# Attention on one core: PV products of two pairs in a row behind the scores and transposes of both, with six P^T buffers

### What is the reference?

```python
def attend(q, k, v, null_k, null_v, bias, mask):    # per batch element, 16 heads of q, one of k and v
    scores = q @ concat(null_k, k).T + bias          # 512 x (1 + 512) per head, masked
    p = softmax(scores, axis=-1)
    return p @ concat(null_v, v)                     # 512 x 64 per head
```

### Which lines change?

TensorE's loop issues no products at even steps and those of two pairs, p - 5 and p - 4, at odd steps. The SBUF buffers of P^T go from four to six, and the waits for a free buffer follow.

```diff
--- before.py
+++ after.py
@@ -657,6 +657,7 @@
     NG = HP * QT
     NP = NG * B
     ROUND = QT * B
+    PT = 6
     with ExitStack() as stack:
         m = Memory(nc, stack, f"att{l}")
         if cosine:
@@ -665,7 +666,7 @@
             bias = [[[m.sb(f"bias{n}{hh}{q}", [P, P * (q + 1)]) for q in range(QT)] for hh in range(2)] for n in range(2)]
         sc = [c.h[:, QT * n:QT * (n + 1), :].rearrange("p t d -> p (t d)").rearrange("p (h s) -> p h s", h=2) for n in range(4)]
         pr = [m.sb(f"pr{n}", [P, 2, S]) for n in range(4)]
-        pt = [m.sb(f"pt{n}", [P, 2 * S]) for n in range(4)]
+        pt = [m.sb(f"pt{n}", [P, 2 * S]) for n in range(PT)]
         nmax, rsum, rinv = (m.sb(x, [P, B, QT, H]) for x in ("nmax", "rsum", "rinv"))
         rexp = m.sb("rexp", [P, B, 2, DH])
         rb_sb = m.sb("rb_sb", [P, B, P])
@@ -700,7 +701,7 @@
         def pt_and_turned(p):
 
             blocks = 2 * (steps[p][1] + 1)
-            return pt[p % 4][:, 0:P * blocks].rearrange("p (c n s) -> p c n s", n=2, s=DH), turned_tile(turn_of(p), blocks)
+            return pt[p % PT][:, 0:P * blocks].rearrange("p (c n s) -> p c n s", n=2, s=DH), turned_tile(turn_of(p), blocks)
 
         def group_ap(tile, G):
 
@@ -777,8 +778,8 @@
             def take_pt(p):
                 e = turn_of(p)
                 dve.wait_ge(turned, 2 * (e + 1))
-                if p >= 4:
-                    dve.wait_ge(pv_done, p - 3)
+                if p >= PT:
+                    dve.wait_ge(pv_done, p - PT + 1)
                 nc.vector.tensor_copy(*pt_and_turned(p)).then_inc(t_copied[e % 2], 1)
 
             def invert(G):
@@ -825,8 +826,8 @@
             def take_pt(p):
                 e = turn_of(p)
                 a.wait_ge(turned, 2 * (e + 1))
-                if p >= 4:
-                    a.wait_ge(pv_done, p - 3)
+                if p >= PT:
+                    a.wait_ge(pv_done, p - PT + 1)
                 nc.scalar.activation(*pt_and_turned(p), ACT.Copy).then_inc(t_copied[e % 2], 1)
 
             def take_rb(G):
@@ -897,7 +898,7 @@
                 for kb in range(q + 1):
                     for hh in range(2):
                         last = nc.tensor.matmul(o_ps[DH * hh:DH * (hh + 1), p % B, :], c.v[:, QT * b + kb, :],
-                                                pt[p % 4][:, P * ((q + 1) * hh + kb):P * ((q + 1) * hh + kb + 1)], start=(kb == 0), stop=(kb == q))
+                                                pt[p % PT][:, P * ((q + 1) * hh + kb):P * ((q + 1) * hh + kb + 1)], start=(kb == 0), stop=(kb == q))
                 last.then_inc(pv_done, 1)
 
             scores(0)
@@ -909,7 +910,8 @@
                     turn(p - 1)
                 if p % B == 2 and p > B:
                     turn_sums(p // B - 1)
-                if p >= 4:
+                if p >= 5 and p % 2:
+                    values(p - 5)
                     values(p - 4)
 
 
```

### What did one profiled run look like?

How to read it: one execution, slowest core, us unless ns; L and a number is a source line. 1 busy time by engine, 2 the same in 40 slices (tenths; PEclk the granted TensorE clock), 3 DMA queues, 4 the chain that set the end, 5 groups by cost and what they waited for, 6 DMA issues and landing times. The chain is left out here.

```text
span 2643.7 us, 46415 instructions
## 1 busy us (share of the span) xinstructions
PE 2086.2 (79%) x16286; PEld 1474.1 (56%) x16287; DVE 1094.3 (41%) x3083; ACT 957.4 (36%) x2531; POOL 674.9 (26%) x1062
## 2 busy tenths in 40 slices
PE   2989998787999893799758843966799989459990
PEld 2557775654777563476545632863467766326660
DVE  5368882265888421010034322016478871211112
ACT  0268881055887400111111310213577760012220
POOL 1112211275111114300145253026711111330005
PEclk8999999998999995899958975987899999679995
DMA  2021106000000002223222341430000000621113
GB/s 72 17 61 42 42 22 221 6 14 17 18 18 18 20 0 94 74 95 110 75 71 80 107 147 54 159 123 14 12 22 18 18 20 1 215 67 44 46 36 102
DMA packets 105965, 158.31 MB, mean 60 GB/s; under 512 B 14586, under 2 KB 74896, under 8 KB 105772
## 3 DMA queue, kind: packets, MB, share of 16 engines
q1 hardware_dynamic: 89196, 112.77, 13.3%
q0 software_dynamic: 16576, 42.99, 4.8%
HBM read 120.53 MB, written 47.27 MB: 63 GB/s over the span
## 5 line engine op out<-in xcount | busy, mean ns | idle before, releaser
L818 ACT ACTIVATE att_pr<-all_h,att_nmax 128x128 f32<-128x128 f32 (+3 forms) x768 | 424.0, 555 | 91.9 <-DVE att_nmax L774 90.8
L774 DVE CUSTOM_DVE_ANT_0 all_h<-att_s_ps,att_bias,mem_nsn 128x128 f32<-128x128 f32 (+3 forms) x768 | 390.8, 547 | 135.2 <-PE att_s_ps L864 77.1
L899 PE MATMUL att_o_ps<-att_pt,mem_v 128*64 128x128 f32 x3840 | 293.1, 282 | 4.4 <-DVE mem_qt L793 1.5
L864 PE MATMUL att_s_ps<-mem_kt,mem_qt 64*128 64x512 f32 (+3 forms) x1536 | 290.5, 449 | 0.0
L876 PEld LDWEIGHTS att_t_ps<-all_ident,att_pr 64*128 64x128 f32 x3840 | 183.4, 139 | 108.0 <-issue 42.8
L899 PEld LDWEIGHTS att_o_ps<-att_pt,mem_v 128*64 128x64 f32 x3840 | 203.2, 136 | 31.6 <-issue 7.0
L876 PE MATMUL att_t_ps<-all_ident,att_pr 64*128 64x64 f32 x3840 | 188.0, 223 | 11.0 <-DVE att_pt L782 10.1
L754 POOL COPY att_rexp<-att_rinv 128x512 f32<-128x512 f32 x96 | 58.6, 611 | 513.6 <-DVE att_rinv L786 513.6
L1019 PE MATMUL out_y_ps<-out_wo,mem_qt 128*128 128x256 f32 x768 | 178.3, 385 | 8.9 <-ACT out_pn_t L967 8.9
L782 DVE COPY att_pt<-att_t_ps 128x256 f32<-128x256 f32 (+3 forms) x240 | 177.7, 740 | 1.0 <-PE att_t_ps L876 1.0
L1466 PE MATMUL exp_f_h_ps<-exp_f_xs_t,cw_f_w 128*128 128x512 f32 (+1 forms) x512 | 172.1, 495 | 1.5 <-DVE exp_f_xs_t L1503 1.5
(11 more groups left out here) (310 smaller groups left out, 3088.2 us busy)
## 6 DMA issues: line engine op xcount, KB each, us to landing
cw_f_w<-in_L_ffn_w_dram SPq DMA_DIRECT2D x16, 1024.0 KB, 8.9
cw_f_w<-in_L_ffn_W_dram SPq DMA_DIRECT2D x16, 1024.0 KB, 8.2
band<-rev SPq DMA_DIRECT2D x2, 4096.0 KB, 28.1
att_bias<-band SPq DMA_DIRECT2D x32, 256.0 KB, 2.9
til_c_xs<-sorted SPq DMA_DIRECT2D x40, 128.0 KB, 2.1
expert<-til_c_ys POOLq DMA_DIRECT2D x40, 128.0 KB, 2.0
til_f_xs<-sorted SPq DMA_DIRECT2D x40, 128.0 KB, 2.0
expert<-til_f_ys POOLq DMA_DIRECT2D x40, 128.0 KB, 2.0
```

Of the source, the lines that this page charges most:

```text
L774: nc.vector.tensor_tensor_reduce(sc[p % 4][:, hh, 0:n], s_ps[(2 * p + hh) % 3][:, 0:n], bias_ap(i, q, hh), -1.0, c.nsn[:, b, q, h:h + 1], ...
L818: nc.scalar.activation(pr[p % 4][:, hh, 0:n], sc[p % 4][:, hh, 0:n], ACT.Exp, scale=-1.0, bias=nmax[:, b, q, h:h + 1], accum_out=rsum[:, b ...
L864: nc.tensor.matmul(s_ps[k % 3][:, 0:n], c.qt[d, i, tok], c.kt[d, b, 0:n], start=False, stop=True).then_inc(s_ready, 1)
L899: last = nc.tensor.matmul(o_ps[DH * hh:DH * (hh + 1), p % B, :], c.v[:, QT * b + kb, :], pt[p % 4][:, P * ((q + 1) * hh + kb):P * ((q + 1) ...
```

### How fast was the old version?

| | before |
|---|---|
| median time | 2645.29 us (2643.4 to 2652.23) |
| the profiled execution | 2645.7 us |
| its span | 2643.7 us |
| mean granted TensorE clock | 0.887 |
| PE busy | 2086.2 us (79%) |
| DVE busy | 1094.3 us (41%) |
| ACT busy | 957.4 us (36%) |

### What happened to the run time?

New time over old: 1.0199, so slower.

| | before | after |
|---|---|---|
| median time | 2647.92 us (2643.4 to 2654.17, 8 runs) | 2702.64 us (2693.76 to 2703.76, 8 runs) |
| ratio | | 1.0199, 95% interval 1.0182 to 1.0216 |
| span of the profiled execution | 2643.7 us | 2699.2 us |
| mean granted TensorE clock | 0.887 | 0.889 |

A forecast was written before the change was run, and what follows sets the result against it. The prediction took TensorE as close to the bound in the attention stages, with VectorE near it. Per head pair +0.4 us, switch saving included, and some +0.5 us for the write-out gave +17 us at the lower end: 2662 us, range 2622 to 2692.

The forecast's parts named there:

- Half as many array switches: TensorE in the attention stages: 192 of 384 switches between array modes go, 0.24 us each, saving 46 us at most.
- The score bank chain: Three score banks, short intervals: the second mask product waits for VectorE's read; 512 columns, 1.46 us work under 2.1 us chain.
- the signs of the forecast: Per head pair by query tile: +0.6 us for 512 columns, +0.5 for 384, -0.2 for 256, -0.5 for 128.
- The write-out just before a short interval: VectorE's 0.69 us write-out of products before a short interval: some +0.5 us more in the 128 and 256 column tiles.
- The sum: Over 24 head pairs, 0.7 to 0.9 us each: about +17 to +22 us, saving included; lower end taken.
- The rival outcome of 2620 us: VectorE runs ahead, stalls are half those counted, most of the 46 us is kept; chance of faster 0.25.

### Why the direction was right and the size was wrong

**The main cause of the outcome.** The kernel became slower (2647.92 to 2702.64 us) because the new order leaves every second interval between scores without P^T x V products, and at these short intervals TensorE waits for VectorE: for a score bank to be read, and for a transposes bank to be copied out. Neither engine got more work (TensorE was busy for 2086.2 us before and 2082.1 us after, VectorE for 1094.3 and 1088.4). 47.4 us of the loss lie in the three score loops, from the first to the last mask product of each attention stage (756.5 us together before, 803.9 after). With VectorE's reductions cut to 128 columns in both kernels the cost of the new order in these loops was 21.2 us, and with one P^T copy in four, that of the second pair of each group, shortened to 256 columns as well 0.5 us. With the reductions complete, shortening that copy alone gave the new order 36.8 us back. The six buffers alone changed nothing (ratio 1.0006, 0.9992 to 1.0021). In one head pair of the third stage, TensorE's steps from block to block, each at the shortest time that it has in any trace of these kernels, come to 29.59 us in the old order and 27.63 in the new one; what lies above that, its waiting, rose from 1.8 to 5.9 us.

**Half as many array switches, 0.24 us each, at most 46 us saved: borne out by the rows.** In the kernel after, a block of 32 products takes 1.90 us to the next scores, where two blocks of 16 took 1.03 us each before, 0.16 us less in all; and eight transposes are followed by scores after 0.25 us, where they were followed by products after 0.34 us before.

```profile
2038.58 1.97 PE L900 MATMUL att_o_ps<-att_pt,mem_v 128*64 128x128 f32 x32
2040.48 0.34 PE L861 MATMUL att_s_ps<-mem_kmask,all_ones_b 64*128 64x384 bf16 x2
```

That is 0.25 us per switch, an estimate of 48 us in 192 switches; the steps without a wait above, 29.59 and 27.63 us, give 47 us in 24 head pairs. The saving is contained in the net loss. The Trainium skill, page "TensorEngine Tiling (Array Packing)", section "Key Properties", says that changing the tiling mode drains TensorE. By that rule, a switch between these 64-row products and the 128-row P^T x V products costs a fixed time whatever the block's length, and the trace agrees: before, blocks of 4, 8, 12 and 16 products took 0.37, 0.59, 0.81 and 1.03 us to the next scores, which is 0.055 us for each product and 0.15 us besides, and the 32 products after took 1.90 us, which leaves 0.14 us.

**The score bank chain: right.** The forecast put 1.46 us of work into a short interval with 512 columns, under a chain of 2.1 us from the start of a pair's scores until VectorE has read its first score bank and the second mask product of the next pair may start. It started after 2.10 us (2023.08 to 2025.18), and the work took 1.45 us. In the 512-column tile, where almost nothing else delays TensorE, +0.6 us per head pair was forecast and +0.45 measured. Over the four tiles the forecast (+0.4 us with 8 x 0.24 us of saving in it) stands for about 2.3 us more waiting; the waiting in front of the scores rose by 2.1 us.

**The missing term: the P^T copy chain. This is the step that failed.** The forecast weighed one resource of TensorE's short interval, the three score banks, and not the other, the two transposes banks. Once per group of four pairs the transposes of the sums come between those of two pairs, so the later of the two needs the bank of the earlier, and waits until VectorE has done two reductions and then the earlier pair's copy. In the 256-column tile this was 2 x 0.48 us and then 1.22 us for 1,024 columns of P^T, and TensorE started 1.0 us late. Before, the products of one pair stood in between and hid part of it (0.52 us late); the weight loads for the transposes waited 32.9 us for VectorE's copies then, the sign that the chain was already close, and 80.7 us after. In large part because of it the 128-column tile, forecast at -0.5 us, came out at +0.46, the 256-column one at +0.25 for -0.2, and the 384-column one at +0.91 for +0.5. With that copy cut to 256 columns these became -0.07, -0.56 and +0.65 us against the kernel before: the signs of the forecast. The waiting in front of the transposes rose by 2.0 us per head pair, as much as that in front of the scores.

The Trainium skill, page "PSUM — Partial Sum Buffer", section "PSUM: the matmul accumulator", gives 8 banks of 2 KiB per partition. The attention's tiles (three of 2 KiB for scores, two of 4 KiB for transposes, called transposes banks here, one of 2 KiB for products) come to 16 KiB, so neither ring of buffers can grow as it stands; no run here shows that, and a third transposes tile wasn't tried.

**The write-out just before a short interval, some 0.5 us per head pair: too high.** VectorE scales and writes out a group's products in one operation of 0.69 us. In the 128-column tile of the kernel after it starts at 2020.05 us, and the reduction behind it ends in time for a mask product at 2021.06. Without it the chain would have let that start at 2020.82 (scores complete at 2020.37, then 0.04, 0.35 and 0.06 us): 0.24 us. In the 256-column tile the same sum gives 0.04 us. That is an estimate of 0.28 us per head pair, 7 us in all. With the write-out moved one step later the kernel was 69 us slower than the changed one, and TensorE waited 72.7 us for the bank of the products, where it had waited 1.3 us.

**The sum.** The terms of the forecast come to +0.9 us per head pair, and it took +0.7, the lower end; a head pair took 2.07 us longer in steady state. With the copy short the four tiles stood at +0.48 us against the kernel before, 0.4 below the +0.9, half of which is the write-out; the full copy puts 1.59 us on top, more than all the other terms together. The rival outcome of 2620 us, that VectorE runs ahead and the stalls are half as long, fell with the same rows: in the short interval with 512 columns VectorE had been idle for 1.27 us, waiting for the scores that TensorE had just issued, when it began to read them at 2024.36.

**What stays open.** The two profiled spans differ by 8 us more than their score loops. 2.8 us of that lie in the ends of the attention stages, behind the last scores. The rest wasn't traced to a cause: outside the loops the kernels with the old order took 1884.5 to 1887.2 us and those with the new one 1887.4 to 1900.2 us. With both cuts, 128-column reductions and the short copy, the orders are level in the loops, not 47 us apart, though TensorE's steps are 1.96 us per head pair shorter in the new one. There its waiting is 2.4 us per head pair instead of 0.4: its weight loads still wait 54.1 us for score banks, against 50.8 us in the old order, and 23.2 us for copies, against none. So the two cuts take away the net loss and not all of the waiting, and no kernel here ran the new order without it.

### What carries over to other kernels?

An order in which the engine that bounds the kernel does long blocks between others' results hides those engines; gathering the long blocks saves switches and uncovers the gaps that they filled. Before such a change, list for the interval that loses its filler every buffer that its instructions reuse, and for each the whole chain in the other engine's own order, with what stands ahead of the release. A short wait that already shows in the trace (32.9 us here) marks a chain with no slack. At such places it grew by about what was taken from in front of it: from 0.52 to 1.0 us in the 256-column tile, where products of 0.46 us with their switch went, and from 0.20 to 0.86 us in the 128-column tile, where 0.68 us went.

### What did the runs show that was not expected?

- One kind of copy, 32 of them in a stage, of which 24 became shorter, decides more than the copies' share of VectorE's work: 0.80 us less in a copy of 1.22 us brought the next transposes forward by 0.79 us in the new order. In the loops the short copy was worth 36.8 us with full reductions and 34.5 us with light ones in the new order, 13.8 us with light ones in the old order.
- ScalarE in place of VectorE for that copy took the wait along: weight loads for the transposes waited 48.2 us for ScalarE, up to 1.4 us at a time, and the loops gained 10.9 us only.
- A score bank chain shows only in part as idle time of the products. In the 384-column tile of the kernel after both mask products stand in one row of 0.72 us instead of 0.34 us; the weight loads' waits show it better (101.0 us for score banks, where the products' own idle time shows 49.4).
